# Second graph convolution: one tile's first-edge rows gathered plainly and turned by TensorE, index copy moved

### Which function is being tuned?

```python
h = relu(layernorm(x))
h = gelu(layer_norm(gcn(h, W1, b1)))          # convolution 1
h = gelu(layer_norm(gcn(h, W2, b2)) + h0)     # convolution 2, h0 = relu(layernorm(x))
x = x + h                                     # then relu(layernorm(x)) feeds convolution 3
out = x + gcn(relu(layernorm(x)), W3, b3)     # convolution 3

def gcn(x, W, b):    # self loops added, symmetric normalisation
    return segment_sum(norm[:, None] * (x @ W)[src], dst) + b
```

### What was edited?

In convolution 2 the first edge's rows of the first tile of a pair are gathered by a plain copy into buffers of their own (`First`, which lie in the weights of convolution 1), and TensorE transposes them into the same PSUM sum with four more matmuls. The second tile's are still added in flight. The plain gather skips nothing: a node without an edge gets index N + its row, and the 128 rows of `H[1]` from N on are filled with zeros at the start. In convolution 2 the copy of the next gathers' indices goes from the middle of VectorE's turn to its end.

```diff
+        First = [Whi[0][:, k, :].bitcast(F32) for k in range(4)]
...
+                sp.wait_ge(consts, 6)
+                for k in range(2):
+                    sp.dma_start(H[1][N:N + P, k * 2 * P:(k + 1) * 2 * P],
+                                 root[k][:, :, :].bitcast(F32).rearrange("p a j -> p (a j)")).then_inc(zero_out, 16)
...
+                link(nc.vector.tensor_scalar(row[:, 3:4], row[:, 0:1], float(N), None, ALU.add))
...
+                    if k < 2:
+                        link(nc.vector.scalar_tensor_tensor(rows_from[:, :, k], tmp[1], row[:, 3:4], tmp[0],
+                                                            ALU.mult, ALU.add))
...
-                    def gather(p, c, rows, landed, op):
-
-                        pool.indirect_dma_start(rows, None, H[q][0:N, :],
+                    def gather(p, c, rows, landed, op, end=N):
+
+                        pool.indirect_dma_start(rows, None, H[q][0:end, :],
...
-                    def gather_first(p):
+                    def gather_first(known, p, k):
 
                         pool.wait_ge(idx_made.sem, idx_made.upto(p))
-                        pool.wait_ge(self_in.of(p), self_in.upto(p))
-                        pool.sem_inc(gather_go, 1)
-                        for j in range(2):
+                        if second and has(known, k - 4):
+                            pool.wait_ge(agg_done.sem, agg_done.upto(p.after(-4)))
+                        for j in range(2):
+                            if second and j == 0:
+                                pool.sem_inc(gather_go, 1)
+                                gather(p, j, First[p.slot(4)], g_in, ALU.bypass, N + P)
+                                continue
+                            if second or j == 0:
+                                pool.wait_ge(self_in.of(p), self_in.upto(p))
+                                pool.sem_inc(gather_go, 1)
                             gather(p, j, SelfP[p.slot(4)][:, j, :], g_in, ALU.add)
...
-                        if has(known, 5):
+                        if not second and has(known, 5):
                             indices(p.after(5))
...
                         if has(known, 0):
                             normal(known, p, 1)
+                        if has(known, 5):
+                            indices(p.after(5))
...
+                        if second:
+                            for f in range(KD):
+                                nc.tensor.matmul(agg[:, 2 * f * P:(2 * f + 1) * P],
+                                                 First[p.slot(4)][:, f * P:(f + 1) * P], ident[:, :],
+                                                 is_transpose=True, start=False, stop=False, skip_group_check=True)
```

More of the change, by code:

```diff
@@ L212, in gnn_kernel @@
         win_made, win_turned = sem("windows_made"), sem("windows_turned")
-        tables_read = sem("tables_read")
+        tables_read, zero_out = sem("tables_read"), sem("zeros_out")
         self_in = Landed("self_in", 4)
@@ L296, in _ @@
                         load_weights(m)
+                sp.wait_ge(zero_out, 32)
                 sp.wait_ge(w_free, len(WK))
@@ L563, in _ @@
                     link(nc.vector.tensor_scalar(tmp[1], tab[:, 3, :], -1.0, 1.0, ALU.mult, ALU.add))
-                    link(nc.vector.scalar_tensor_tensor(rows_from[:, :, k], tmp[1], float(NOWHERE), tmp[0],
-                                                        ALU.mult, ALU.add))
-                    if k == 2:
+                    if k < 2:
+                        link(nc.vector.scalar_tensor_tensor(rows_from[:, :, k], tmp[1], row[:, 3:4], tmp[0],
+                                                            ALU.mult, ALU.add))
+                    else:
+                        link(nc.vector.scalar_tensor_tensor(rows_from[:, :, k], tmp[1], float(NOWHERE), tmp[0],
+                                                            ALU.mult, ALU.add))
                         link(nc.vector.tensor_scalar(tmp[1], tab[:, 3, :], -1.0, None, ALU.add))
@@ L763, in general_rows, with general_products @@
                 sp.wait_ge(g_self, reloaded)
+            def general_products(pe):
+                general_tensor(pe)
+                pe.wait_ge(g_self, reloaded)
             def general_gathers(pool):
@@ L869, in _ @@
                     if_general("gpsimd", pool, general_gathers)
-                    def gather(p, c, rows, landed, op):
-                        pool.indirect_dma_start(rows, None, H[q][0:N, :],
+                    def gather(p, c, rows, landed, op, end=N):
+                        pool.indirect_dma_start(rows, None, H[q][0:end, :],
                                                 bass.IndirectOffsetOnAxis(ap=idx[p.slot(4)][:, c:c + 1], axis=0),
-                                                bounds_check=N - 1, oob_is_err=False, compute_op=op)\
+                                                bounds_check=end - 1, oob_is_err=False, compute_op=op)\
                             .then_inc(landed.of(p), 16)
@@ L916, in body @@
                                 gather_over(0, p.after(k), k)
-                                gather_first(p.after(k))
+                                gather_first(0, p.after(k), k)
                         if second and has(known, 0):
@@ L924, in body @@
                         if has(known, 4):
-                            gather_first(p.after(4))
+                            gather_first(known, p.after(4), 4)
                         if first and has(known, 0):
@@ L1215, in _ @@
                 def _(pe):
-                    if_general("tensor", pe, general_tensor)
+                    if_general("tensor", pe, general_products)
                     def aggregate(p):
```

### What does the profiler show before the change?

The page is one execution under the profiler, slowest core; times in us unless marked ns, Lnnn a source line. Parts: engine busy times, 40 slices in busy tenths (PEclk is TensorE's granted clock), DMA queues, the critical chain, the costliest instruction groups (busy, mean ns, idle before and its releaser), DMA issues. The chain is left out here.

```text
span 3340.8 us, 59090 instructions
## 1 busy us (share of the span) xinstructions
PE 2851.2 (85%) x15721; PEld 2367.4 (71%) x15721; DVE 2660.6 (80%) x6384; ACT 1909.2 (57%) x2847; POOL 2215.2 (66%) x1619
## 2 busy tenths in 40 slices
PE   8233369999999997988888888888859999999999
PEld 2022258888888886777777777777748888888888
DVE  9899968888888886899999999999944444545444
ACT  0256557777676775677777777777743333333333
POOL 0122267777777774999999999999855555555553
PEclk9999999999999998999999999999979999999999
DMA  3399978888888885899999999999869999999996
GB/s 127 150 381 418 417 223 213 216 218 217 217 211 221 211 217 156 243 278 280 284 279 279 278 279 281 278 281 280 258 202 287 285 289 290 284 289 288 285 289 211
DMA packets 321118, 867.69 MB, mean 260 GB/s; under 512 B 78801, under 2 KB 79987, under 8 KB 321064
## 3 DMA queue, kind: packets, MB, share of 16 engines
q1 hardware_dynamic: 190120, 682.00, 57.6%
q0 software_dynamic: 130944, 185.08, 29.5%
HBM read 653.10 MB, written 307.81 MB: 288 GB/s over the span
## 5 line engine op out<-in xcount | busy, mean ns | idle before, releaser
L873 POOL DMA_INDIRECT gathered<-H,idx x1062 | 1624.3, 1530 | 580.9 <-issue 314.3
L1241 PE MATMUL out<-Whi,ahi 128*128 128x512 f32 x2832 | 765.9, 392 | 0.7 <-ACT ahi L941 0.7
L1241 PE MATMUL out<-Wlo,ahi 128*128 128x512 f32 x2832 | 759.3, 390 | 0.0
L1241 PE MATMUL out<-Whi,alo 128*128 128x512 f32 x2832 | 739.2, 390 | 0.1
L941 ACT ACTIVATE ahi<-agg 128x1024 fp32r<-128x1024 f32 x354 | 360.6, 1019 | 644.9 <-PE agg L1232 558.2
L1241 PEld LDWEIGHTS out<-Wlo,ahi 128*128 128x128 f32 x2832 | 531.9, 188 | 115.6
L1241 PEld LDWEIGHTS out<-Whi,alo 128*128 128x128 f32 x2832 | 531.5, 188 | 110.8 <-DVE alo L1064 0.5
L1241 PEld LDWEIGHTS out<-Whi,ahi 128*128 128x128 f32 x2832 | 517.7, 189 | 98.9 <-ACT ahi L941 1.1
L1232 PE MATMUL agg<-sv,vhi 128*128 128x256 f32 x1416 | 385.2, 304 | 157.6 <-DVE sv L1058 155.8
L1056 DVE TENSOR_TENSOR vlo<-gathered,vhi 128x512 fp32r<-128x512 f32 x354 | 243.4, 688 | 319.0 <-ACT vhi L935 184.4
L1064 DVE TENSOR_TENSOR alo<-agg,ahi 128x1024 fp32r<-128x1024 f32 x354 | 429.6, 1214 | 27.0 <-ACT ahi L941 26.7
(11 more groups left out here) (168 smaller groups left out, 3409.0 us busy)
## 6 DMA issues: line engine op xcount, KB each, us to landing
gathered<-H SPq DMA_DIRECT2D x351, 512.0 KB
H<-ho SPq DMA_DIRECT2D x250, 512.0 KB, 9.6
x<-in_x_dram SPq DMA_DIRECT2D x165, 512.0 KB, 8.7
X<-x SPq DMA_DIRECT2D x117, 512.0 KB
x<-X SPq DMA_DIRECT2D x117, 512.0 KB
out_dram<-conv SPq DMA_DIRECT2D x117, 512.0 KB
H<-x SPq DMA_DIRECT2D x48, 512.0 KB, 9.6
gathered<-H,idx POOLq DMA_INDIRECT x1062
```

Source lines behind the costliest of these rows:

```text
L873: pool.indirect_dma_start(rows, None, H[q][0:N, :], bass.IndirectOffsetOnAxis(ap=idx[p.slot(4)][:, c:c + 1], axis=0), bounds_check=N - 1, ...
L1241: m = nc.tensor.matmul(Out[2 * p.slot(2) + j][:, :], a[p.slot(2)][:, c:c + P], w[q][:, f, :], start=False, stop=stop and f == KD - 1, skip ...
```

### What were the times without the change?

| what | before |
|---|---|
| median of 3 runs | 3340.67 us (3340.22 to 3343.28) |
| profiled execution, its time / its span | 3342.63 us / 3340.8 us |
| convolution 2, 2250 to 2350 us: VectorE busy | 97.75 us of 100 |
| the same: GpSimd / TensorE / ScalarE busy | 92.82 / 84.78 / 73.27 us |
| the same: DMA busy share, bandwidth | 0.94, 278 GB/s |
| GpSimd's residual additions of two turns on end start at | 1802.51 and 1811.77 us |

### Did it help?

Run time went down by 1.7%.

The change took the kernel from 3341.0 to 3283.4 us (medians of four runs each), a ratio of 0.9825 with a 95% interval of 0.9808 to 0.9842. That is 57.6 us or, over 118 turns, 0.49 us a turn. The profiled execution took 3280.32 us with a span of 3278.5 us. It lies in convolution 2: the busy times of convolution 1 (360 to 1350 us) agree in the two traces within 2 us on every engine, and in the last 880 us, which are convolution 3, TensorE is busy 865.2 us before and 865.3 after.

What follows compares the result with a forecast made beforehand. VectorE, with GpSimd close behind, was taken to set convolution 2's turn. The smallest relief, 0.79 us over 118 turns, gave 93 us at most; three quarters, 70 us, were kept: 3270 us, range 3236 to 3318.

Steps and rivals of the forecast that it cites:

- the term that was priced: VectorE's index copy in convolution 2, moved to the turn's end: 1238 to 453 ns, 0.79 us less per turn.
- one that the sum had set aside as following: GpSimd's saving in convolution 2 from one adding gather made plain: about 1.0 us a turn, so GpSimd follows VectorE.
- The sum's own step: Convolution 2: smallest of three reliefs, VectorE's 0.79 us, over 118 turns: 93 us at most, three quarters kept, 70 us.
- GpSimd's relief: One of GpSimd's two adding gathers in convolution 2 becomes plain: 2.05 to 1.06 us, about 1.0 us less.
- TensorE's part: Four added transposes in convolution 2 take 0.5 us, fitting into TensorE's 1.4 us of waiting and leaving about 0.9 us.
- The DMA's part: Convolution 2: zero rows add reads, the plain gather spares the read of what it adds to; load about level.
- The rival: DMA engines bind in convolution 2; zero rows cost 0.34 us a turn or 40 us, ending at 3381 us; slower 0.06.

### Why was the prediction right, and which step of it failed?

**The main cause** is the plain gather. With it and its transposes alone, the index copy left in its old place in the middle of VectorE's turn, the kernel took 3291.2 us: 50 of the 58 us from 3341.0 to 3283.4. It shortened GpSimd's row of work in convolution 2, two adding gathers, one plain gather, a small power and two residual additions, which in the kernel before followed each other without a recorded wait, 9.5 us in three turns of four. The gather that became plain fell from 2.07 to 1.56 us in that run, and the mean turn from 9.40 to 8.95. That GpSimd alone set the turn before is not shown: its adding gathers were held up about 0.5 us each beside VectorE's large operations, and a useless copy in VectorE's turn, which starts 0.07 us ahead of the operation it was put before, made the turns with a long last gather 9.59 instead of 9.53 us.

**The time** was forecast at 3270 us, 3236 to 3318, faster with a chance of 0.89; it was 3283.4. The direction and range held. That 70 us came near the measured 58 is in part luck: the term that was priced did not come about as a gain, and the gain came from one that the sum had set aside as following.

**The sum's own step failed.** I took VectorE's own work to set the turn and priced the gain at 0.79 us a turn, by which the index copy would get shorter at the end of the turn, cut to three quarters. The copy did get shorter, from 1238 to 163 ns, by more than forecast. But it had waited for GpSimd's additions to end, and at its new place that wait fell to the next small sum, which rose from 147 to 784 ns. The wait moved to the next operation held up by the same additions. That it got shorter came with the plain gather: with the copy left in its old place the copy took 794 ns. That I read the copy as waiting the additions out was right; to count the wait as VectorE's to save was not.

**GpSimd's relief was listed, but mis-sized.** I compared a plain gather of 1.06 us with an adding one of 2.05 and took 1.0 us. The two stood beside different VectorE work. At the same place it was 2.07 against 1.49 us; with the zero rows skipped again the gather still took 1489 ns, so the rows weren't the reason. With VectorE's sum out of its way it took 1.07 us.

**Moving the copy** alone did give 33 us (3308.3), for a reason that I hadn't seen. In the kernel before GpSimd's last gather starts within 0.05 us of VectorE's subtraction for the high/low split, and whichever is first delays the other: 1.55 against 2.08 us for the gather. With the copy just ahead of the subtraction the gather is short in 69 of 88 turns instead of 21 of 85. It then starts ahead of the subtraction in all 88, by 0.11 to 0.12 us where it is short and by 0.02 to 0.05 where it is long; what decides between the two is open. Adding a second, useless copy there and leaving the first in place also made the kernel faster, 3324.2 us. The two parts don't add up (50 and 33 us alone, 58 together): with both, the last gather starts earlier, inside another VectorE operation, and is long in all 90 turns. The move then adds 8 us to the plain gather's 50.

**TensorE's part held**: its wait was 1.40 us a turn before and 0.43 after, with four more transposes. **The DMA's part held** in the main: from 1400 to 2200 us the share was 0.94 before and after, of a turn 0.52 us shorter, so that the load of a turn fell by some 0.5 us where it was expected to stay level. The gathers' queue fell from 30.8% to 27.9% of the engines' time while its bytes rose from 44.85 to 56.22 MB, and leaving the zero rows out, 99 KB a pair by the queue's bytes, changed nothing that the runs resolve (3281.4 us). The rival, that the DMA engines bind and the time ends at 3381 us, did not come about. Nor were the DMA engines at their limit in the kernel before: with the copy moved alone and all gathers as they were, their share rose to 0.96 and the mean turn fell from 9.40 to 9.07 us.

After the change a turn passes through both engines: halving VectorE's centring, 0.53 us of work, brought 3251.8 us and a turn 0.26 us shorter.

### What carries over to other kernels?

When an operation of a few numbers takes a microsecond, look at what ends when it ends, and then ask which operation stands next in line: moving the victim hands the wait on, shortening the holder shortens it. When two engines are both over 90% busy and neither has a recorded wait, look for the swollen operations on each: here VectorE's copy waited for GpSimd's additions (1.24 us, against 0.16 at its new place), and GpSimd's gathers were held up by VectorE (2.08 us against 1.55), so the turn ran through both. A gather's price must be read beside the same neighbours as at the place where it is to run.

### What did the runs show of the hardware?

- An indirect gather of 128 rows of 2 KB on GpSimd took 1.06 us plain and 1.55 us adding; each took about 0.5 us longer (1.47 to 1.58, and 1.97 to 2.18) when it began inside a large VectorE operation with both tensors in SBUF. Beside the centring, which reads PSUM, the plain one stayed at 1.03 to 1.08 us.
- Order of start decided to within a few hundredths of a microsecond who loses: in 30 turns of the kernel before, the gather was short exactly where it started no later than the subtraction, and then `sv` (VectorE's selection matrix, next in its line) took 0.50 instead of 0.35 us. The Trainium skill, SBUF — State Buffer, section Who interferes with whom, states that a VectorE instruction with two SBUF inputs contends with a GpSimd instruction that reads SBUF, and that "Issue order, not op shape, decides who blocks"; the trace agrees, with 1.55 against 2.08 us. With a copy put just ahead of the subtraction the recorded starts of the two tell less: the gather was ahead in every turn, and short only where it led by 0.11 us or more.
- VectorE's copy of three integers and a sum over two numbers a row both waited until GpSimd's additions ended (1814.83 against 1814.80 us), while the statistics and the low-part subtraction, which read PSUM, ran beside them at 0.68 and 1.2 us.
- The adding gather that began inside or just beside a large VectorE operation ended 1.41 to 1.47 us behind that operation's end, whether it took 2.08 us (beside the subtraction, kernel before), 2.05 (early inside `y`, VectorE's sum with the residual, after the change) or 1.71 (late inside `y`, with half of the centring).
- Still open is what the last gather's end has to do with `sv`: it ends 0.40 to 0.46 us behind `sv` in the short turns of the kernel before and in all turns after the change, but 1.15 to 1.19 us behind it in the long turns of the kernel before; no run here isolates that.
